# The padding rows of the top-2 experts' lists, written in another stage

### Which function is being tuned?

```
x = x + cross_attention_0(layernorm(x), ctx)         # 16 heads, not causal
x = x + top1_experts(layernorm(x))                   # 8 experts, 128 x 128 each
x = x + causal_attention_1(layernorm(x), ctx)        # 16 heads
x = x + top2_experts(layernorm(x))                   # 8 experts, width 352, the 2 best for each token
```

### Which lines change?

The fills are taken out of SP's program of the top-1 expert stage and put into SP's program of the first attention: the spare list ahead of the first load, one list after each of the five loads, and the last three lists behind them. The wait for all fills goes along with them, so it now stands at the end of the first attention. The bytes and the number of fills are the same.

```diff
@@ attention(l, own)
-            cleared = s("cleared")
+            cleared, filled = s("cleared"), s("filled")
...
+                def fill(first, n):
+
+                    sp.dma_start(sorted_in[first:first + n * T].rearrange("(n p) d -> p n d", p=T),
+                                 padding[:, 0:1, :].broadcast_to([128, n, ROW])).then_inc(filled, 16)
+
+                if not causal:
+                    fill(E * LIST, E)
                 for g in range(QK_BUFS, NG):
                     load(g)
+                    if not causal:
+                        fill((g - QK_BUFS) * LIST, LIST // T)
+                if not causal:
+                    for e in range(NG - QK_BUFS, E):
+                        fill(e * LIST, LIST // T)
+                    sp.wait_ge(filled, 16 * (E + 1))
                 for g in range(NG - QK_BUFS, NG):
                     sp.wait_ge(qk_in[g % QK_BUFS], g // QK_BUFS * QK_IN)
...
@@ experts0()
-            filled = s("filled")
...
-                    def fill(first, n):
-
-                        sp.dma_start(sorted_in[first:first + n * T].rearrange("(n p) d -> p n d", p=T),
-                                     padding[:, 0:1, :].broadcast_to([128, n, ROW])).then_inc(filled, 16)
-
                     for g in range(QK_BUFS):
                         load_side(sp, 1, g, "k", early_in[1])
                     load_weights()
-                    fill(E * LIST, E)
                     for n in range(NG):
-                        fill(n * LIST, LIST // T)
                         store_queries(Group(n // 2, n % 2))
                         if n >= 2 and n - 2 < QK_BUFS:
                             early(n - 2)
                     for p in range(2):
                         sp.wait_ge(q_out[p], STORED * (NG // 2))
-                    sp.wait_ge(filled, 16 * (E + 1))
```

### Where does the old version spend its time?

One profiled execution on the slowest core, in us unless ns is written; L12 is line 12 of the kernel. 1 busy time (PEld: TensorE's weight loads), 2 busy tenths in 40 slices (PEclk: granted clock), 3 DMA queues, 4 the chain that ended last, 5 costly groups with the idle time before them and its releaser, 6 DMA issues. The chain is left out here.

```text
span 859.0 us, 21674 instructions
## 1 busy us (share of the span) xinstructions
PE 663.4 (77%) x7687; PEld 455.3 (53%) x7717; DVE 483.1 (56%) x1275; ACT 386.3 (45%) x948; POOL 348.7 (41%) x506
## 2 busy tenths in 40 slices
PE   1566458898998789997289989888631999999980
PEld 1334236675775445443146656555521778877760
DVE  1677557675773477776166788888542222222214
ACT  0344235575776011212045666666621565566640
POOL 4354341000010233443124468777873345545450
PEclk9978678998999699999589999999955999999995
DMA  3449941453400999999704444400011221222208
GB/s 87 134 137 200 216 144 25 85 105 73 92 3 2 177 254 214 188 235 212 138 3 76 76 88 97 97 25 24 31 47 49 57 58 53 63 59 56 54 29 296
DMA packets 90199, 87.16 MB, mean 101 GB/s; under 512 B 7784, under 2 KB 83824, under 8 KB 87024
## 3 DMA queue, kind: packets, MB, share of 16 engines
q1 hardware_dynamic: 81520, 74.70, 40.6%
q0 software_dynamic: 4352, 8.99, 3.4%
q10 hardware_dynamic: 4224, 2.10, 0.8%
HBM read 43.99 MB, written 41.76 MB: 100 GB/s over the span
## 5 line engine op out<-in xcount | busy, mean ns | idle before, releaser
L870 DVE TENSOR_REDUCE nm<-bank 128x8 f32<-128x1024 f32 x128 | 156.0, 1222 | 56.3 <-PE bank L643 54.3
L773 ACT ACTIVATE pr<-bank 128x512 f32<-128x512 f32 x256 | 147.2, 604 | 83.1 <-PE bank L667 74.5
L1579 DVE TENSOR_TENSOR exac<-bank,exsi 128x352 f32<-128x352 f32 x72 | 37.7, 524 | 126.7 <-PE bank L1485 72.2
L1039 POOL TENSOR_SCALAR_AFFINE_SELECT pr<-pr 128x1024 f32<-128x1024 f32 x64 | 70.0, 1094 | 67.1 <-ACT pr L773 66.8
L1460 POOL DMA_INDIRECT results<-exy,exre x72 | 70.9, 985 | 33.5 <-issue 33.5
L682 PE MATMUL bank<-pr,values 128*9 128x128 f32 x2048 | 81.5, 278 | 1.2 <-POOL pr L1039 1.2
L664 PE MATMUL bank<-qq,kk 48*128 48x128 bf16 x1024 | 75.7, 221 | 8.5 <-issue 5.3
L1322 PE MATMUL bank<-e0ch,expert_w 128*128 128x512 f32 x128 | 72.0, 645 | 8.2 <-DVE e0ch L1234 8.1
L667 PE MATMUL bank<-mt,pick 64*128 64x128 bf16 x1024 | 75.7, 221 | 0.0
L1068 POOL DMA_INDIRECT sorted_in<-rrrow,rrpli x64 | 63.3, 990 | 14.1 <-issue 14.1
L1499 PEld LDWEIGHTS bank<-down_w,exat 128*128 128x128 f32 (+1 forms) x432 | 58.9, 191 | 18.6 <-issue 6.5
(11 more groups left out here) (205 smaller groups left out, 1302.2 us busy)
## 6 DMA issues: line engine op xcount, KB each, us to landing
sorted_in<-padding SPq DMA_DIRECT2D x8, 2145.0 KB
k_parts<-pj_parts SPq DMA_DIRECT2D x16, 384.0 KB, 2.9
kk<-k_parts SPq DMA_DIRECT2D x32, 192.0 KB
qq<-q_parts SPq DMA_DIRECT2D x32, 192.0 KB
exx<-sorted_in SPq DMA_DIRECT2D x72, 65.0 KB
kk<-k_parts SPq DMA_DIRECT2D x32, 128.0 KB
qq<-q_parts SPq DMA_DIRECT2D x32, 128.0 KB
q_parts<-pj_parts SPq DMA_DIRECT2D x8, 384.0 KB, 3.0
```

Source lines behind the costliest of these rows:

```text
L773: act.activation(probs[c], st_bank[(n * NC + c) % ST][:], ACT.Exp, scale=scale).then_inc(exp_s, 1)
L870: dve.tensor_reduce(neg_max[n % 2][:, u * 2 * C4:(u + 1) * 2 * C4], score_banks(n, u).rearrange("q (h k) -> q h k", k=T), AX_X, ALU.max, n ...
L1039: pool.affine_select(out=probs_pair[u][:], in_=probs_pair[u][:], compare_op=ALU.is_ge, fill=0.0, base=0, pattern=[[0, 2 * C4], [1, T]], ch ...
```

### How fast was the old version?

| what | value |
|---|---|
| time, median of 3 runs | 855.02 us (853.82 to 855.93) |
| the profiled execution: its time | 860.9 us |
| its span | 859.0 us |
| busy: PE / DVE / ACT / POOL | 77% / 56% / 45% / 41% |
| DMA packets, bytes | 90,199, 87.16 MB |
| fills: 8 of 2,145.0 KB and 1 of 520.0 KB | 17,680 KB in all |
| HBM read, written | 43.99 MB, 41.76 MB |

### What happened to the run time?

Run time went up by 1.9%.

The changed kernel takes 872.27 us (median of 9 runs, 869.27 to 877.67) against 855.88 us of the kernel before (median of 10). The ratio is 1.0189, with a 95% interval of 1.0165 to 1.0212: slower by 16 us, where 851.0 us and at most 866 us had been forecast.

A forecast was written before the change was run, and what follows sets the result against it. The expert stage's tail was taken as bound by transfers, its middle by compute. Winning 5.6 us there and allowing 1.5 us of overrun in the first attention gave -4.1 us: 851.0 us, range 847.5 to 866.

The forecast's parts named there:

- the tail of the expert stage would shrink by 5.6 us: End of the top-1 expert stage: bound by transfers, 9.7 us from last query store to second attention becomes 4.1.
- the middle of that stage is bound by compute: Middle of the top-1 expert stage: taken as bound by compute, so moving the fills wins only the tail.
- the fills would end at about 275 us: First attention: four fills of 10.3 us from 234 us end about 275; 1.5 us allowed for overrunning the closing wait.
- the loads of keys and queries would still come in time: First attention: each load, behind one fill of about 10 us, should still come before its group needs it.
- the stops of TensorE in the middle of its matmuls: First attention: one 2.50 us stop behind a load, without a semaphore, read as code arriving late behind transfers.
- the sum: Whole kernel: -5.6 us for the expert stage's tail, +1.5 us for overrun in the first attention, -4.1 us together.
- the way to the other side: First attention: three more stops of about 4 us each, fills overrunning by 3 us, 864 us; chance of slower 0.38.

### Why was the prediction wrong?

The main cause: with the fills in the first attention, in bursts that keep the DMA queues mostly full from about 150 to 288.5 us, TensorE's own code, pages of 16 KB with 256 instructions each, comes late. In the profiled execution TensorE stood still at 11 page borders for 18.5 us, where it had 2 such stops of 5.3 us before, and with the lower clock behind five of them the stage took 172.8 us in place of 155.1. In a second pair of executions it was 171.2 in place of 159.1. With four of the lists put into the stage in one burst it took 164.9 us and the kernel 862.85, 1.0147 times the kernel before beside it; with the same four lists let go in 49 small pieces it took 154.4 us and the kernel 853.58, 0.9997 times the kernel before beside it. The bytes and the stage are the same in both, in the one case crowded behind the last load and in the other spread out, so what costs there is the backlog and not the bytes. For all the lists this is shown only in part: in 49 pieces they left 3 stops and a stage of 152 to 153 us in two traced executions (847 and 852 us), but three untraced ones took 858 to 862.

Point by point:

- That the tail of the expert stage would shrink by 5.6 us, since the last store of queries no longer stands behind a fill: right. From that store to the second attention it was 9.71 us and is 3.50, and the stage took 146.7 and then 140.4 us.
- That the middle of that stage is bound by compute and would win nothing: right. From the first to the last store of queries it was 96.42 us in both kernels.
- That the fills would end at about 275 us and run over the end of the first attention by about 1.5 us: wrong. A fill took about 12 us in the stretch behind the last load (188 GB/s from 244 to 284 us), not the 10.3 that had been read from the expert stage, and the fills ended at 288.5 us, 13 us later than forecast. The attention grew still more, to 296.8 us, so the wait for them held nothing up.
- That the loads of keys and queries would still come in time: right. TensorE has no wait for them in the stage, and with four lists in one burst behind the last load, where none of them can hold up a load, the stage still took 164.9 us.
- The step that failed is the stops of TensorE in the middle of its matmuls. A stop of 2.50 us behind a load was read rightly as code that comes late behind transfers, but the sum gave such stops no term: they were kept as the way to the other side, with three more stops and 864 us, and the range ended at 866. The fills brought nine more in the one pair of executions and three more in the other, which added 13.2 and 8.7 us of standing still. The forecast also counted one stop in the stage of the kernel before, where its trace has two: the second, of 2.84 us at 199.38, also follows a load. During the loads the DMA share was 0.72 to 0.77, and the fills raise it to 1.19. The page rate would have warned: this stage goes through a page in about 6 us, so every one of some 22 pages had to get through queues that the fills keep full, and in the two traced executions 11 and 7 of them did not come in time. At 1.38 us of stage for each us of stop, a straight line through eight traced executions, these two pairs among them, the 18.5 - 5.3 = 13.2 us of added stops make 18 us, beside the 17.7 measured.
- Why the expert stage bears the same fills: there, in the kernel before, TensorE goes through its instructions at about a quarter of the rate (106 matmuls in 21 us, where the first attention has 230 in 11). A page lasts about 25 us there, and one whose transfer started 6.4 us after the border still came in time; the stage has no stop for code of 0.5 us or more.

Open: the medians lie 16 us apart, but no pair of traces shows as much. In the first pair of profiles, 9.4 us apart, the two stages give 11.4 us and the stages that the change doesn't touch take 2 us of it back; in the second pair, 13.2 us apart, the two stages give 7.3 us and the others 6. What moves these others by some us between executions is not known. Nor is it settled why the kernel with all fills paced took 847 and 852 us in the two traced executions and 858 to 862 in three others, or why the kernel with four lists paced, whose trace has the shorter tail, is no faster than the kernel before in the median.

### What carries over to other kernels?

A stage with little DMA traffic isn't free room for bulk transfers: here TensorE's code came by DMA too, and came late behind the fills. Work out how long a page of 256 instructions lasts the busiest engine, and look for "issue" stops at distances of multiples of 256 instructions; a stage that used up a page in about 6 us stopped at 11 of some 22 borders under fills of about 12 us each, and one whose pages lasted 25 us at none. If the transfers must go there, let them go in small pieces, each released by the progress of the work, with gaps in which the queues run dry, and not in bursts of megabytes: four lists in pieces of 2 or 3 tiles cost the stage nothing (154.4 us), but the kernel wasn't faster than before either, and all nine lists in pieces of about twice that size were 1.3% slower in the untraced executions. So leaving the fills where they were was as good as any placement measured here.

### What did the runs show of the hardware?

TensorE's code came in as 65 packets of 16,384 bytes on a queue of the kind "instruction". With the queues idle the next page was mostly started 0.3 to 0.6 us after TensorE had gone into a new one, and the packet itself took 0.9 us. Under the fills the packet took 1.0 to 1.9 us, but its start mostly came 2 to 6 us after the border, so the wait lies ahead of the packet. A stop ended 1.3 to 1.5 us after the packet was in. How the DMA engines let the queues take turns no run here shows. The Trainium skill, "DMA: Bandwidth & Descriptors", section "Queues, rings and completion order", says that each engine goes round the queues and drains a whole packet of several descriptors from one before it switches.
